# Loading the key weights as f32 in 11 pieces on the rows' queue and casting them on chip, with the first two tiles sharing each piece

**Trace summary.** The page is one execution under the profiler, slowest core; times in us unless marked ns, Lnnn a source line. Parts: engine busy times, 40 slices in busy tenths (PEclk is TensorE's granted clock), DMA queues, the critical chain, the costliest instruction groups (busy, mean ns, idle before and its releaser), DMA issues.

```text
span 2224.3 us, 48870 instructions; the slowest of 8 cores (2219.5 to 2224.3 us)
## 1 busy us (share of the span) xinstructions
PE 2100.3 (94%) x19040; PEld 1600.7 (72%) x19040; DVE 1094.7 (49%) x2288; ACT 692.4 (31%) x1099; POOL 82.5 (4%) x134
## 2 busy tenths in 40 slices
PE   1999999999999999999999648999999999999998
PEld 1788444666666666666666447888888888888887
DVE  3784000566666666666666514444444444443442
ACT  2464000555555555555555401000000000000000
POOL 0000000000000000000000000000000000000000
PEclk9999999999999999999999879999999999999999
DMA  9757643699999898988887899999989999999992
GB/s 217 254 202 182 138 77 56 96 136 137 136 137 133 137 135 138 136 133 133 132 130 129 149 217 213 197 189 193 193 193 193 194 193 193 193 193 179 196 202 53
DMA packets 620833, 358.06 MB, mean 161 GB/s; under 512 B 497088, under 2 KB 567104, under 8 KB 614464
## 3 DMA queue, kind: packets, MB, share of 16 engines
q1 hardware_dynamic: 536992, 232.37, 57.7%
q0 software_dynamic: 43008, 78.13, 24.3%
q10 hardware_dynamic: 40608, 44.44, 7.2%
HBM read 286.17 MB, written 25.17 MB: 140 GB/s over the span
## 4 chain that ended last, share of the span: by engine, by line
PE 91%; DMA 4%; SPq 3%; issue 1%; DVE 1%; ACT 0%; ACTq 0%; DVEq 0%; POOLq 0%
PE ps_all L1091 19%; PE ps_all L1072 19%; PE ps_all L603 7%; PE ps_all L657 7%; PE ps_all L719 6%; PE ps_all L733 6%; PE ps_all L720 6%; PE ps_all L677 5%; PE ps_all L666 5%; PE ps_all L689 4%; PE ps_ka L562 3%; PE ps_kb L564 3%; SPq L1002 2%; DMA xa<-x_ln 2%; PE ps_x L548 1%; DMA wkv_bf<-wkv_t 1%
## 5 line engine op out<-in xcount | busy, mean ns | idle before, releaser
L1091 PE MATMUL ps_all<-wg_r,xnT 128*128 128x256 bf16 x4096 | 452.2, 273 | 7.4 <-DMA wg_r<-w_nat 7.4
L1072 PE MATMUL ps_all<-wo_r,oT 128*128 128x256 bf16 x4032 | 445.2, 273 | 14.7 <-DMA oT<-o_row 14.7
L1152 DVE TENSOR_SCALAR w_nat<-q_st,scz 128x128 bf16<-128x128 int32 x1024 | 267.5, 343 | 370.4 <-DMA wg_r<-w_nat 370.4
L1091 PEld LDWEIGHTS ps_all<-wg_r,xnT 128*128 128x128 bf16 x4096 | 401.8, 98 | 55.2 <-issue 7.7
L1072 PEld LDWEIGHTS ps_all<-wo_r,oT 128*128 128x128 bf16 x4032 | 395.6, 98 | 61.7 <-issue 15.0
L913 ACT ACTIVATE P<-ps_all,negm 128x2048 bf16<-128x2048 f32 (+7 forms) x256 | 313.3, 1225 | 246.0 <-DVE negm L845 246.0
L845 DVE TENSOR_REDUCE negm<-ps_all 128x1 f32<-128x2048 f32 (+7 forms) x256 | 347.7, 1358 | 81.7 <-PE ps_all L720 64.8
L719 PE MATMUL ps_all<-kn,qn 128*128 128x512 bf16 (+1 forms) x640 | 230.4, 360 | 11.5 <-ACT P L913 7.1
L720 PE MATMUL ps_all<-krT,qr 128*128 128x512 bf16 (+1 forms) x640 | 225.3, 360 | 0.0
L842 DVE TENSOR_TENSOR ps_all<-ps_all,mask_sb 128x256 f32<-128x256 f32 x256 | 110.1, 430 | 184.9 <-PE ps_all L720 181.9
L733 PE MATMUL ps_all<-v,PT 128*128 128x128 bf16 x2304 | 173.4, 221 | 25.7 <-DMA PT<-P 22.7
(11 more groups left out here) (64 smaller groups left out, 1491.6 us busy)
## 6 DMA issues: line engine op xcount, KB each, us to landing
q_st<-q_t SPq DMA_DIRECT2D x62, 1024.0 KB, 9.7
xa<-x_ln SPq DMA_DIRECT2D x32, 1024.0 KB, 7.1
wo_r<-wout_t POOLq DMA_DIRECT2D x64, 512.0 KB, 11.9
wh<-wh_t POOLq DMA_DIRECT2D x32, 640.0 KB, 8.6
x_t<-x_ln ACTq DMA_DIRECT2D x64, 256.0 KB, 4.4
out_own<-x_t ACTq DMA_DIRECT2D x64, 256.0 KB, 3.6
wqd_bf<-wqd_t POOLq DMA_DIRECT2D x12, 1024.0 KB, 8.1
xn_scr<-xnT_own SPq DMA_DIRECT2D x1, 8192.0 KB, 28.9
```

What stands on the lines that cost most here:

```text
L1072: mm = pe.matmul(bank(rt // 2)[:, (rt % 2) * 256:(rt % 2) * 256 + 256], oT[:, K * NT + rt * 128:K * NT + rt * 128 + 128], wo_r[b % 4][:, k ...
L1091: mm = pe.matmul(bank(4 + rt // 2)[:, (rt % 2) * 256:(rt % 2) * 256 + 256], xnT[:, K * NT + rt * 128:K * NT + rt * 128 + 128], wg_r[b % 4] ...
L1152: op = ve.tensor_scalar(out=w_nat[b % 2][:, w:w + 128], in0=q_st[b % 2][:, w:w + 128], scalar1=scz[oc % 2][:, col:col + 1], scalar2=scz[oc ...
```

**Old kernel.**

| quantity | value |
|---|---|
| time, median of 3 runs | 2229.29 us (2226.51 to 2231.51) |
| profiled execution, its time | 2225.85 us |
| its span on the slowest core | 2224.3 us |
| TensorE busy | 2100.3 us (94%) |
| VectorE busy | 1094.7 us (49%) |
| ScalarE busy | 692.4 us (31%) |
| products of the key weights, 1024 matmuls | 129.6 + 129.5 us |

**Task.**

```python
# D=4096, 32 heads, KV latent 512, rope 64; per sequence of 2048 rows (4 of them)
xn = _layernorm(x, axis=-1)
c_q = xn @ w_q_down                      # 4096 -> 1536
c_kv = xn @ w_kv_down                    # 4096 -> 512
k_rope = rope(xn @ w_k_rope)             # 4096 -> 64
scores = (q_nope @ wuk) @ c_kv.T + rope(q_rope) @ k_rope.T
probs = softmax(causal(scores / sqrt(192)))
s = ((probs @ c_kv) @ wuv) @ w_out
g = silu(xn @ (qweight * scales + scaled_zeros).T + bias)
out = x + s * g
```

**Modification.** The weights `wkv_t` are no longer cast by a DMA of GpSimd. SyncE's queue, which also loads the rows, brings them as f32 in eleven pieces of three blocks (the last has two) into three buffers `ws`. ScalarE casts the even pieces and VectorE the odd ones into `wkv_bf`; a piece j is loaded once piece j - 3 is cast. TensorE transposes tiles 0 and 1, and then multiplies both with each piece once it is cast; tile 2 is transposed between pieces. The statistics and the normalising of the first tiles are placed anew between the casts: until t = 4 they run one tile ahead, then two.

```diff
--- before.py
+++ after.py
@@ -206,6 +206,8 @@
         xnb = [at(f"xnb{k}", [128, D], BF16, R5 + 36 * KB + 8 * KB * k) for k in range(2)]
         xa = [at(f"xa{k}", [128, 2048], F32, R5 + 52 * KB + 8 * KB * k) for k in range(4)]
         xa += [at(f"xa{k + 4}", [128, 2048], F32, R3 + 8 * KB * k) for k in range(2)]
+
+        ws = [at(f"ws{k}", [128, 3 * 576], F32, (R2, R2 + 6912, R4)[k]) for k in range(3)]
         wqd_bf = [at(f"wqd_bf{k}", [128, D], BF16, R5 + 52 * KB + 8 * KB * k) for k in range(4)]
 
 
@@ -265,7 +267,9 @@
         att_ld = sem("att_ld")
         pad_set = sem("pad_set")
 
-        wkv_ld = [sem(f"wkv_ld{k}") for k in range(4)]
+        ws_ld = [sem(f"ws_ld{k}") for k in range(3)]
+        w_even = sem("w_even")
+        w_odd = sem("w_odd")
         xa_ld = [sem(f"xa_ld{k}") for k in range(6)]
         a_stat = sem("a_stat")
         a_aggr = sem("a_aggr")
@@ -357,6 +361,13 @@
         def position(t):
             return 2 * t + 1 if t < 8 else 2 * ORDER[t - 8]
 
+        def piece(j):
+
+            return range(3 * j, min(3 * j + 3, 32))
+
+        def cast_done(engine, j):
+            engine.wait_ge((w_even, w_odd)[j % 2], j // 2 + 1)
+
         @blk.sync
         def _(sp):
             def load_half(u):
@@ -366,15 +377,30 @@
 
             sp.dma_start(out=cf_sb[:], in_=consts_f[:]).then_inc(const_ld, 16)
             sp.dma_start(out=ident[:], in_=ident_d[:]).then_inc(const_ld, 16)
-
-            for u in range(4):
-                load_half(u)
-            sp.wait_ge(wkv_ld[0], 16)
+            def load_weights(j):
+                if j >= 3:
+                    cast_done(sp, j - 3)
+                n = 576 * len(piece(j))
+                sp.dma_start(out=ws[j % 3][:, 0:n].rearrange("p (k m) -> p k m", m=576),
+                             in_=wkv_t[:, 3 * j:3 * j + len(piece(j)), :]).then_inc(ws_ld[j % 3], 16)
+
+
+            load_half(0)
+            load_half(1)
+            load_weights(0)
+            load_weights(1)
+            load_half(2)
+            load_half(3)
+            load_weights(2)
+            load_weights(3)
+            load_weights(4)
             load_half(4)
+            load_weights(5)
             load_half(5)
+            for j in range(6, 11):
+                load_weights(j)
             sp.dma_start(out=cosk[:], in_=cos_k[:]).then_inc(tab_ld, 16)
             sp.dma_start(out=sink[:], in_=sin_k[:]).then_inc(tab_ld, 16)
-            sp.wait_ge(wkv_ld[2], 16)
             for u in range(6, 32):
                 sp.wait_ge(a_norm, u - 5)
                 load_half(u)
@@ -390,13 +416,6 @@
         def _(gp):
             gp.memset(kr_pad[0][:], 0.0).then_inc(pad_set, 1)
             gp.memset(kr_pad[1][:], 0.0).then_inc(pad_set, 1)
-            for k in range(4):
-                if k == 0:
-                    gp.wait_ge(xa_ld[2], 16)
-                if k == 2:
-                    gp.wait_ge(xa_ld[4], 16)
-                gp.dma_start(out=wkv_bf[:, 4608 * k:4608 * k + 4608].rearrange("p (k m) -> p k m", k=8),
-                             in_=wkv_t[:, 8 * k:8 * k + 8, :]).then_inc(wkv_ld[k], 16)
             for m in range(12):
                 if m < 4:
                     gp.wait_ge(a_norm, (27, 28, 31, 32)[m])
@@ -435,26 +454,51 @@
                         ps_tr[:, 512:768].rearrange("p (m n) -> p m n", m=2)
                         ).then_inc(a_trcp, 1)
 
+            def copy_rows(t):
+                n = 4 * t + 3
+                ac.wait_ge(a_xtr, n + 1)
+                ac.copy(xnT_of(t)[:, 24:32, :], ps_x[n % 3][:].rearrange("p (c n) -> p c n", c=8)
+                        ).then_inc(a_cp3, 1)
+
+            def cast_weights(j):
+                ac.wait_ge(ws_ld[j % 3], 16 * (j // 3 + 1))
+                n = 576 * len(piece(j))
+                ac.copy(wkv_bf[:, 1728 * j:1728 * j + n], ws[j % 3][:, 0:n]).then_inc(w_even, 1)
+
             ac.wait_ge(const_ld, 32)
             deviation(0)
             normalise(0)
+            cast_weights(0)
+            copy_rows(0)
             deviation(1)
-            for t in range(18):
+            normalise(1)
+            copy_rows(1)
+            cast_weights(2)
+            cast_weights(4)
+            deviation(2)
+            normalise(2)
+            cast_weights(6)
+            copy_rows(2)
+            cast_weights(8)
+            cast_weights(10)
+            deviation(3)
+            normalise(3)
+            for t in range(3, 18):
                 if t == 3:
                     latent_row(0)
                     latent_row(1)
-                if t + 1 < 16:
+                if 5 <= t < 15:
                     normalise(t + 1)
                 if t < 16:
-                    n = 4 * t + 3
-                    ac.wait_ge(a_xtr, n + 1)
-                    ac.copy(xnT_of(t)[:, 24:32, :], ps_x[n % 3][:].rearrange("p (c n) -> p c n", c=8)
-                            ).then_inc(a_cp3, 1)
+                    copy_rows(t)
                 if t >= 4:
                     latent_row(t - 2)
-                if t >= 3:
-                    copy_transposed(t - 3)
-                if t + 2 < 16:
+                copy_transposed(t - 3)
+
+                if t < 5:
+                    deviation(t + 1)
+                    normalise(t + 1)
+                if 4 <= t < 14:
                     deviation(t + 2)
             copy_transposed(15)
             for m in range(12):
@@ -505,11 +549,40 @@
                 ve.tensor_tensor(kr_pad[t % 2][:, 96:128], kr_a[:, 32:64], kr_b[:, 0:32], ALU.add
                                  ).then_inc(a_rope, 1)
 
-            for t in range(2):
+            def copy_rows(t, q):
+                n = 4 * t + q
+                ve.wait_ge(a_xtr, n + 1)
+                ve.tensor_copy(xnT_of(t)[:, 8 * q:8 * q + 8, :],
+                               ps_x[n % 3][:].rearrange("p (c n) -> p c n", c=8)).then_inc(a_cp, 1)
+
+            def cast_weights(j):
+                ve.wait_ge(ws_ld[j % 3], 16 * (j // 3 + 1))
+                n = 576 * len(piece(j))
+                ve.tensor_copy(wkv_bf[:, 1728 * j:1728 * j + n], ws[j % 3][:, 0:n]).then_inc(w_odd, 1)
+
+            def describe(t):
                 for c in range(8):
                     statistics(t, c)
                 moments(t)
-            for t in range(18):
+
+            describe(0)
+            for q in range(3):
+                copy_rows(0, q)
+            cast_weights(1)
+            describe(1)
+            for q in range(3):
+                copy_rows(1, q)
+            cast_weights(3)
+            cast_weights(5)
+            describe(2)
+            cast_weights(7)
+            for q in range(3):
+                copy_rows(2, q)
+            cast_weights(9)
+            describe(3)
+            for t in range(3, 18):
+
+                ahead = t + 1 if t < 5 else t + 2
                 for q in range(4):
                     if q == 0 and t == 3:
                         rotary_row(0)
@@ -517,16 +590,14 @@
                     if q == 1 and t >= 4:
                         rotary_row(t - 2)
                     if t < 16 and q < 3:
-                        n = 4 * t + q
-                        ve.wait_ge(a_xtr, n + 1)
-                        ve.tensor_copy(xnT_of(t)[:, 8 * q:8 * q + 8, :],
-                                       ps_x[n % 3][:].rearrange("p (c n) -> p c n", c=8)
-                                       ).then_inc(a_cp, 1)
-                    if t + 2 < 16:
-                        statistics(t + 2, 2 * q)
-                        statistics(t + 2, 2 * q + 1)
-                if t + 2 < 16:
-                    moments(t + 2)
+                        copy_rows(t, q)
+                    if ahead < 16:
+                        statistics(ahead, 2 * q)
+                        statistics(ahead, 2 * q + 1)
+                if ahead < 16:
+                    moments(ahead)
+                if t == 4:
+                    describe(6)
 
         @blk.tensor
         def _(pe):
@@ -549,23 +620,32 @@
                                       xnb[t % 2][:, K * 128:K * 128 + 128], ident[:])
                 tr.then_inc(a_xtr, 1)
 
+            def products(t, K):
+                pe.matmul(ps_ka[t % 2][:, 0:288], xnT_of(t)[:, K, :], wkv_bf[:, K * 576:K * 576 + 288],
+                          start=(K == 0), stop=(K == 31))
+                mm = pe.matmul(ps_kb[t % 2][:, 0:288], xnT_of(t)[:, K, :],
+                               wkv_bf[:, K * 576 + 288:K * 576 + 576],
+                               start=(K == 0), stop=(K == 31))
+                if K == 31:
+                    mm.then_inc(a_kv, 1)
+
             def latent(t, q):
-                xt = xnT_of(t)
-                if q == 0 and t >= 2:
+                if q == 0:
                     pe.wait_ge(a_row, t - 1)
                     pe.wait_ge(a_rowb, t - 1)
                     pe.wait_ge(a_prod, 2 * (t - 1))
                 wait_copied(4 * t + q)
-                if t == 0:
-                    pe.wait_ge(wkv_ld[q], 16)
```

(38 more changed lines are left out.)

**Effect.** Run time stayed within half a per cent, up by 0.34%.

| quantity | before | changed |
|---|---|---|
| median | 2229.76 us | 2237.72 us |
| ratio to before | | 1.0034, 95% interval 1.0022 to 1.0046 |
| profiled execution, spans of the cores | 2219.5 to 2224.3 us | 2218.3 to 2233.5 us |

The changed kernel is slower by 0.34%, about 7.6 us. A few executions of either kernel in which one die ran over 100 us longer are left out of the ratio, but not of the medians.

What follows compares the result with a forecast made beforehand. The prediction took loads to set the pace of the first 81 us, with TensorE gapless afterwards. Its terms, -3 + 5.4 + 2 = +4.4 us, gave 2233.5 us, range 2219 to 2242 us.

Steps and rivals of the forecast that it cites:

- The direction: Sign of the whole kernel's time change: slower given chance 0.45, same 0.3, faster 0.25.
- the start of tile 3: End of the load-paced first stretch: tile 3 ready at 78 us against 81 us before, 3 us won.
- the slow restarts of TensorE: First stage: one restart with slow products, 0.44 us instead of 0.29 each, costing about 2 us.
- the queue's idle times: Rows' queue waiting for the casts of pieces 2 and 6: about 7 us, then another 5 us of stall.
- half 7: Rows arriving behind the shared weight loads: lands near 72 us, with tile 3 ready 6 us later.
- The casts: Added work on ScalarE and VectorE in the first stage: 1,728 columns each, about 1.8 us per cast.
- The gaps: TensorE waits as tiles 4 and 5 are normalised behind the previous tile's copies: about 2.7 us each, 5.4 us.
- What this stretch gains or loses goes to the end: First 81 us: TensorE has no gap afterwards, so any gain or loss there passes fully into the kernel's time.

**Why the kernel became slower, and what of the prediction held.**

The forecast was a slower kernel, by 4.4 us, at 2233.5 us within 2219 to 2242 us; measured were 2237.72 us and a ratio of 1.0034 (1.0022 to 1.0046), 7.6 us. The direction and the main mechanism held. The sizes did not: the start of tile 3 gained less than forecast, the slow restarts of TensorE cost three times the forecast, a third gap was missed, and about half of what the first stage lost came back later. That the total came near the measured one is in part luck: the forecast had 4.4 us lost by the end of the first stage, and 12.3 us were.

**The main cause.** Tiles 4 and 5 are normalised behind the last row copy of the tile before. ScalarE works in program order, so it idles until TensorE has transposed the whole tile (9.75 us ahead of tile 4 on core 7), and then TensorE idles for it: 3.03 us before tile 4 and 3.33 us before tile 5, with products at half clock behind the first gap on all eight cores and behind the second on four. With the normalising put back to two tiles ahead, and loads and casts left alone, both gaps and these slow products went. The first stage ended 9.6 us earlier (238.9 instead of 248.6 us, mean of eight cores), which is most of the 12.3 us by which it had become later, and the mean time fell by about 10 us, from 2236.7 to 2226.5 us. The ratio to the kernel before fell from 1.0034 to 0.9968 (0.9932 to 1.0004). The remaining 2.6 us in the first stage are the third gap and the slower restart at tile 3, described below, less the 1.4 us by which tile 3 starts earlier.

**The start of tile 3: right in kind, too hopeful.** The prediction put the queue's idle times at about 7 and 5 us, since the pieces wait for casts that stand behind the normalising of tiles 1 and 2, and half 7 near 72 us, so that tile 3 would start 3 us earlier than before. The traces show the idle stretches where they were expected, from about 36 us and at about 57 us, but somewhat shorter: about 3.5 and 3 us with no transfer at all on core 1, about 5 and 5 us on core 7. Half 7 is first read at 70.7 to 71.9 us on four cores and at 78.6 to 80.1 us on the other four. On the first four tile 3 started at 77.0 to 78.2 us, as forecast; on the others at 84.8 to 86.4 us. The start moved by 1.4 us on average, from 83.0 to 81.6 us, not by 3. The prediction had taken one core's 81 us as the mark of before, where the eight cores lie between 81.0 and 85.3 us, and had seen no difference between cores. With halves 6 and 7 issued ahead of the last two pieces, the second idle stretch went, tile 3 started at 77.0 us and the stage ended 4.2 us earlier, so this wait was a real but smaller part.

**The casts: sized too high, with little effect.** 1.8 us each were forecast; ScalarE took 1.63 us and VectorE 1.05 us. Their place in the order of two engines, which held the queue back, seems to have cost more than their length; no run separates the two. The Trainium skill (VectorE: DVE Perf Modes, the perf-mode tier table) puts a tensor_copy of f32 in SBUF at twice the plain rate, 1227 ns for 2,048 elements; 1,054 ns for 1,728 in this trace agree with it. With the same eleven pieces brought by the casting DMA, no casts on the engines and no load waiting for one, the first stage ended at 241.0 instead of 248.6 us and the kernel took 1.0008 (0.9998 to 1.0019) of the time before.

**The gaps: nearly right, one missed.** Two gaps of TensorE before tiles 4 and 5, of 2.7 us each, 5.4 us together, were forecast; they measured 3.03 and 3.33 us, 6.4 us. A third of 1.46 us was not foreseen: the first product of tile 2 waits for the copy of tile 0's latents out of its PSUM bank, and ScalarE does this copy only behind the normalising of tile 3.

**The restarts of TensorE: the term that was sized wrong.** One restart at 2 us was forecast. After the start of tile 3 the stage took 13.7 us longer than before; the three gaps are 7.8 us of it, which leaves 5.9 us for products at the lower clock. The starts of the tiles say where they fell. Before, a tile followed the last after 10.0 us on every core. In the changed kernel, in the mean of eight cores, tile 4 came 17.3 us after tile 3, tile 5 15.2 us after tile 4, tile 6 11.2 us after tile 5, and then 10.0 us again. Less the gaps this is 2.8 us of slow restart at tile 3, 1.9 us behind the gap before tile 4 and 1.2 us behind the gap before tile 5. With the normalising two tiles ahead only the first was left, 2.5 us. The timeline of core 1 of the changed kernel shows such a restart at tile 4 and its end:

```profile
94.92 1.01 PE L619 MATMUL ps_x<-ident,xnb 128*128 128x128 bf16 x8 [3.04 <-ACT xnb L438]
95.73 0.45 PE L624 MATMUL ps_ka<-wkv_bf,xnT_own 128*128 128x288 bf16 x1
...
97.41 0.45 PE L626 MATMUL ps_kb<-wkv_bf,xnT_own 128*128 128x288 bf16 x1
97.65 0.36 PE L624 MATMUL ps_ka<-wkv_bf,xnT_own 128*128 128x288 bf16 x1
97.84 0.29 PE L626 MATMUL ps_kb<-wkv_bf,xnT_own 128*128 128x288 bf16 x1
...
109.75 0.61 PE L619 MATMUL ps_x<-ident,xnb 128*128 128x128 bf16 x8 [3.33 <-ACT xnb L438]
110.23 0.28 PE L624 MATMUL ps_ka<-wkv_bf,xnT_own 128*128 128x288 bf16 x1
110.35 0.28 PE L626 MATMUL ps_kb<-wkv_bf,xnT_own 128*128 128x288 bf16 x1
```

Products started 0.24 us apart until 97.65 us and 0.12 us apart from 97.84 us on, the two levels of 1.2 and 2.4 GHz (granted clock 0.50 from 95 to 97.5 us, 1.00 from 98 us on). Behind the gap of 3.33 us before tile 5 the same core ran at full clock from the first product (0.28 us long). Over the eight cores the gap before tile 4 always brought slow products (1.5 to 3.0 us lost), and the slightly longer gap before tile 5 cost nothing on four cores, 1.5 us on one and 2.7 us on three. The Trainium skill (TensorE: Matmul & The Clock Gate, Part 1) says that the number of slow matmuls varies from run to run. These traces show such a variation from core to core, within one execution.

**"What this stretch gains or loses goes to the end": only about half.** The first stage ends 12.3 us later, but the mean span grew by 5.9 us only. 1.6 us came back in the attention stage and 5.2 us between the last exponential and the first copy of the output stage, where the DMA engines are busy all the time. This gift hid part of the errors above: a sum with the right terms in the first stage would have given 12.3 us, against some 7.6 us measured on the slowest core. It also lets the kernel with the normalising two tiles ahead match the one before although its first stage ends later. Why the passage is shorter was not tried. What the traces show, one execution of each kernel, is that it tends to be shorter where the cores leave the first stage less in step:

| kernel | first to last core at the end of the first stage, us | last exponential to first output copy, us |
|---|---|---|
| normalising two tiles ahead, and halves 6 and 7 ahead of the last pieces | 3.4 | 68.5 |
| before | 4.3 | 69.6 |
| pieces by the casting DMA, no casts on engines | 7.3 | 65.4 |
| halves 6 and 7 ahead of the last pieces | 7.5 | 66.4 |
| normalising two tiles ahead | 10.2 | 63.7 |
| changed | 10.6 | 64.4 |

That cores out of step crowd each other less in this passage fits the table and stays a guess.

**What to carry to other kernels.**

When work is moved so that it starts earlier, follow each engine's program order through the first rounds behind it: a step put behind a copy that waits for TensorE turns TensorE's own wait into a loop, and it costs the gap and often a slow restart as well. Here two short gaps and the slow products behind them cost 9.6 us. That is more than the 1.4 us which tile 3 gained in this kernel, and as much as the 9.5 us which it gained when the shared pieces came without casts on the engines. An edit of the order alone took these 9.6 us away. The rest was a matter of the queue: a load that is gated by work on an engine should be gated only by work which that engine can do when the data lands, and a load that needs no gate should not stand behind one that does.

**What the runs showed of the hardware.**

In the kernels that load the weights as f32, one core of each pair (0 and 1, 2 and 3, and so on) is served later than the other. In the changed kernel tile 3 starts at 84.8 and 77.9, 85.5 and 78.2, 77.0 and 85.9, 77.0 and 86.4 us; with two tiles ahead it is 77.3 and 85.7, 86.4 and 77.9, 85.5 and 77.7, 85.8 and 77.4 us. Which of the two is late differs between the two traces. The kernel before has it too, but smaller (81.0 and 85.3 us on cores 0 and 1), and so has the changed kernel with halves 6 and 7 ahead of the last pieces (74.9 and 78.8 us there).

In the changed kernel the late core of each pair also moved less: 280 to 295 GB/s from 43 to 55 us against 314 to 324 on the early one, and 239 to 275 against 344 to 380 from 63 to 70 us. The Trainium skill (HBM Reference, Specifications) says that the two cores of a pair share the bandwidth of one memory, about 358 GB/s each when both stream; 339 and 323 GB/s of busy time were read above, on one core each. What these traces add is that two cores of a pair which run the same program can be 7 to 9 us apart by the time that some 19 MB are in. Not all of it is the rate: the queue of the late core also stood idle longer for its casts, about 10 us on core 7 against 7 us on core 1. Why the shares are uneven was not tried.
